# Moving linear attention's query side from before the edge loop to node blocks behind it, in a graph layer on one Trainium2 core

**Profile.** The page is one execution under the profiler, slowest core; times in us unless marked ns, Lnnn a source line. Parts: engine busy times, 40 slices in busy tenths (PEclk is TensorE's granted clock), DMA queues, the critical chain, the costliest instruction groups (busy, mean ns, idle before and its releaser), DMA issues.

```text
span 1208.1 us, 17903 instructions
## 1 busy us (share of the span) xinstructions
PE 986.6 (82%) x4694; PEld 731.8 (61%) x4695; DVE 761.3 (63%) x1614; ACT 581.4 (48%) x1344; POOL 486.0 (40%) x515
## 2 busy tenths in 40 slices
PE   3999999999697697887777787777777737998798
PEld 2877777777354575665656565656566412433587
DVE  3622222224699267878888877878788885777233
ACT  2234343432323366666666656666665015774143
POOL 3100000003474207777777767777775051333000
PEclk9799999999798669899999989999999868999599
DMA  8122222222331315445454545454552100000011
GB/s 263 47 108 107 107 107 107 107 107 108 102 103 36 117 37 180 140 148 158 141 178 138 177 125 177 141 174 141 157 162 78 35 18 0 0 0 1 1 52 54
DMA packets 42400, 125.10 MB, mean 104 GB/s; under 512 B 9731, under 2 KB 21249, under 8 KB 35842
## 3 DMA queue, kind: packets, MB, share of 16 engines
q0 software_dynamic: 20288, 57.31, 17.2%
q1 hardware_dynamic: 18366, 64.28, 13.7%
q10 hardware_dynamic: 3716, 3.15, 0.8%
HBM read 93.16 MB, written 31.55 MB: 103 GB/s over the span
## 4 chain that ended last, share of the span: by engine, by line
PE 57%; DVE 25%; issue 6%; ACT 5%; DVEq 4%; POOL 2%; SPq 1%; DMA 0%; ACTq 0%; POOLq 0%
PE bank L801 15%; PE bank L895 10%; DVE arena L1260 5%; PE bank L866 5%; PE bank L880 4%; PE bank L1057 4%; PE bank L790 3%; DVE work L1220 3%; DVE arena L1251 3%; DVE work L1182 3%; DVE work L1229 2%; DVEq L51 2%; PE bank L977 2%; PE bank L984 2%; ACT work L670 2%
## 5 line engine op out<-in xcount | busy, mean ns | idle before, releaser
L441 POOL DMA_INDIRECT arena<-table,idxT x416 | 400.0, 961 | 200.8 <-issue 116.4
L1260 DVE TENSOR_TENSOR arena<-arena,bank 128x264 f32 x416 | 177.8, 427 | 73.0 <-PE bank L895 59.9
L895 PE MATMUL bank<-arena,weights 128*128 128x264 f32 x576 | 165.7, 422 | 40.1 <-DVE arena L1260 25.2
L801 PE MATMUL bank<-arena,spare 128*128 128x264 f32 x800 | 190.2, 392 | 7.1 <-ACT arena L527 7.1
L801 PEld LDWEIGHTS bank<-arena,spare 128*128 128x128 f32 x800 | 149.6, 192 | 31.2 <-ACT arena L527 7.5
L895 PEld LDWEIGHTS bank<-arena,weights 128*128 128x128 f32 x576 | 104.3, 201 | 63.5 <-DVE arena L1260 30.1
L866 PE MATMUL bank<-adst,work 128*128 x832 | 112.1, 293 | 18.4 <-issue 18.4
L1154 DVE COPY arena<-bank 128x264 f32<-128x264 f32 x100 | 43.2, 432 | 131.6 <-PE bank L801 131.6
L1251 DVE TENSOR_TENSOR arena<-arena,bank 128x1024 f32<-128x1024 f32 x104 | 124.8, 1202 | 1.7 <-ACT arena L624 1.1
L866 PEld LDWEIGHTS bank<-adst,work 128*128 128x128 f32 x832 | 108.0, 210 | 27.1 <-issue 26.1
L429 POOL TENSOR_TENSOR x_sb<-x_sb,bproj_b 128x6400 f32<-128x6400 f32 x1 | 13.7, 13698 | 253.8 <-PE bank L783 253.8
(11 more groups left out here) (268 smaller groups left out, 1512.4 us busy)
## 6 DMA issues: line engine op xcount, KB each, us to landing
dst_bc<-dstl SPq DMA_DIRECT2D x26, 1024.0 KB, 5.3
table<-arena SPq DMA_DIRECT2D x25, 1056.0 KB, 3.9
arena<-table,idxT POOLq DMA_INDIRECT x416
x_sb<-in_x SPq DMA_DIRECT2D x1, 3072.0 KB
out<-spare SPq DMA_DIRECT2D x24, 128.0 KB
arena<-in_L_gnn_W ACTq DMA_DIRECT2D x1, 2048.0 KB
tiles<-arena SPq DMA_DIRECT2D x1, 1032.0 KB, 5.8
weights<-in_L_mix_Wkv ACTq DMA_DIRECT2D x1, 512.0 KB
```

Source lines behind the costliest of these rows:

```text
L441: g.indirect_dma_start(rows[:, g_ % 3, t, :], None, table_rows, bass.IndirectOffsetOnAxis(idxT[:, k:k + 1].bitcast(U32), 0)).then_inc(S(f" ...
L801: ins = mm(pb[2 + r % 2][:, 0:ROW], xnT[:, s, c, :], w_t[:, c, r, :], start=(c == 0), stop=(c == FC - 1))
L895: mm(sums[(u * SG + t) % 3][:, 0:ROW], oh[mo][:, t, :], rows[:, slot, t, :], start=True, stop=True).then_inc(S("msg_ps"), 1)
L1260: tt(at, at, sums[(u * SG + t) % 3][:, 0:ROW], ALU.add).wait_op(S("acc_added"), added_before, "sem-ge").then_inc(S("acc_added"), 1)
```

**Starting point.**

- Median of 3 runs: 1207.72 us (1205.84 to 1208.54)
- Profiled execution: 1210.42 us, span 1208.1 us
- Busy, share of the span: TensorE 986.6 us (82%), VectorE 761.3 (63%), ScalarE 581.4 (48%), GpSimd 486.0 (40%)
- Mean granted TensorE clock: 0.927 of full speed

**Reference program.**

```python
xn = _layernorm(x)
x = x + gnn(xn, ...) + mix(xn, ...)
x = x + ffn(_layernorm(x), ...)

# gnn: per type r a table h_all[r, n] = W[r] xn[n]; per edge e and head h
scores = leaky(h_src . attn_src + h_dst . attn_dst)
w = exp(scores - amax[dst]);  w = w / segment_sum(w, dst)[dst]
out = segment_sum(h_src * w, dst)

# mix: linear attention over all nodes
q, k = elu(xn Wq) + 1, elu(xn Wk) + 1
context = k^T v;  k_sum = k.sum(nodes)          # per head
attn = (q context) / maximum(q . k_sum, 1e-6)
out = attn Wproj + bproj

# ffn: softmax over 64 slices per head, attention between slices, and back to the nodes
```

**Modification.** The loop of node blocks now stores `xnT` of every block to DRAM, so `acc` has its space for itself and is zeroed at the start. The preparation of the first edge groups (`brk_sum`, `tyoh`, the first one-hot matrices) goes between the first table blocks. The edge loop follows the table. The query side comes behind the loop in node blocks: the kept `xnT` and the weights are read back, the context and the key sums are one matrix (`ctxk`, 132 columns), and the division is made with the nodes on the partitions, which then needs a transpose per block. GpSimd alone divides and adds the edge sums, five blocks at a time; VectorE adds a block's projection after that and takes the block's statistics at once.

The diff, cut to its core:

```diff
@@ sync
+            def store_rows(b, s):
+                sp.wait_ge(S("xnT_ready"), b + 1)
+                sp.dma_start(xnT_d.ap()[ds(b * P, P), :], xnT[:, s, :, :].rearrange("p c n -> p (c n)")).then_inc(S("xnT_stored"), 16)
...
+            sp.wait_ge(S("msg_ps"), 3 * SG + (NSG - 2) * SG)
+            sp.wait_ge(S("mix_stored"), 32)
+            for k, to in enumerate((wqT, wprojT)):
+                sp.dma_start(to.rearrange("p c k -> p (c k)"), mix_d.ap()[k * P:(k + 1) * P, :]).then_inc(S("ld_mix"), 16)
+            sp.wait_ge(S("xnT_stored"), 16 * NB)
+            load_xq(0)
+            load_xq(1)
...
+            for qn in range(2, NCH):
+                load_xq(qn)
@@ gpsimd
+            g.memset(arena2[:, :], 0.0).then_inc(S("acc_zeroed"), 1)
             pool.wait_ge(S("xnT_ps"), NB)
             pool.wait_ge(S("bcast_done"), 1)
             g.tensor_tensor(x_sb[:, :, :], x_sb[:, :, :], bproj_b[:, :].unsqueeze(1).to_broadcast([P, NB, F]), ALU.add).then_inc(S("x_biased"), 1)
...
-            for g_ in range(2):
+            for g_ in range(NSG):
                 gather(g_)
-            pool.wait_ge(S("q_ps"), FC * (NCH + 1))
-            g.memset(arena2[:, :], 0.0).then_inc(S("acc_zeroed"), 1)
-            for g_ in range(2, NSG):
-                gather(g_)
 
             pool.wait_ge(S("rden_ready"), 1)
-            at = acc[:, DVE_BLOCKS:NB, 0:F].rearrange("p b (h d) -> p b h d", h=H)
-            own.link(g.tensor_tensor(at, at, rden[:, DVE_BLOCKS:NB, :].unsqueeze(3).to_broadcast([P, NB - DVE_BLOCKS, H, D]), ALU.mult))
-            g.tensor_tensor(x_sb[:, DVE_BLOCKS:NB, :], x_sb[:, DVE_BLOCKS:NB, :], acc[:, DVE_BLOCKS:NB, 0:F], ALU.add).then_inc(S("x2_ready"), 1)
+            for b in range(0, NB, XG):
+                at = acc[:, b:b + XG, 0:F].rearrange("p b (h d) -> p b h d", h=H)
+                own.link(g.tensor_tensor(at, at, rden[:, b:b + XG, :].unsqueeze(3).to_broadcast([P, XG, H, D]), ALU.mult))
+                g.tensor_tensor(x_sb[:, b:b + XG, :], x_sb[:, b:b + XG, :], acc[:, b:b + XG, 0:F], ALU.add).then_inc(S("gnn_added"), 1)
@@ scalar
-            act.wait_ge(S("proj_taken"), NB + 1)
-            square_dst(0)
-            dst_one_hots(0)
+            act.wait_ge(S("ctx_ps"), 1)
             stage_sums(0)
...
+            def elu_parts(qn):
+                n = width(qn)
+                for c in range(FC):
+                    act.wait_ge(S("q_ps"), qn * FC + c + 1)
+                    s_.activation(qT[:, qn % 2, c, 0:n], pb[c][:, 0:n], ACT.Relu).then_inc(S("qrelu_ready"), 1)
+                    if qn > 0:
+                        act.wait_ge(S("q_ready"), (qn - 1) * FC + c + 1)
+                    s_.activation(q_exp[:, c, 0:n], pb[c][:, 0:n], ACT.Exp).then_inc(S("qexp_ready"), 1)
+
+            def take_turned(b):
+                act.wait_ge(S("attT_ps"), b + 1)
+                s_.activation(attT_lin[:, b % 2, :, :].rearrange("p c n -> p (c n)"), pb[4 + b % 2][:, 0:FC * P], ACT.Copy).then_inc(S("attT_ready"), 1)
@@ tensor
+            def queries(qn):
+                n, k = width(qn), min(4, NB - qn * 4)
+                pe.wait_ge(S(f"xq_here{qn % 2}"), sum(min(4, NB - q * 4) for q in range(qn % 2, qn + 1, 2)) * 16)
+                for c in range(FC):
+                    pe.wait_ge(S("q_ready"), max(qn - 1, 0) * FC + (c + 1 if qn else 0))
+                    for f in range(FC):
+                        ins = mm(pb[c][:, 0:n], wqT[:, f, c * P:(c + 1) * P], xq[qn % 2][:, f, 0:n], start=f == 0, stop=f == FC - 1)
+                    ins.then_inc(S("q_ps"), 1)
+
+            def attend(b):
+                m, at = last_block(b), b % 4 * P
+                pe.wait_ge(S("q_ready"), (b // 4 + 1) * FC)
+                if b >= 2:
+                    pe.wait_ge(S("att_scaled"), b - 1)
+                for c in range(FC):
+                    ins = mm(pb[2 + b % 2][0:m, c * (P + 4):(c + 1) * (P + 4)], qT[:, b // 4 % 2, c, at:at + m], ctxk[:, c, :], start=True, stop=True)
+                ins.then_inc(S("att_ps"), 1)
+
+            def turn_over(b):
+                m = last_block(b)
+                pe.wait_ge(S("att_scaled"), b + 1)
+                if b >= 2:
+                    pe.wait_ge(S("attT_ready"), b - 1)
+                for c in range(FC):
+                    ins = tr(pb[4 + b % 2][:, c * P:c * P + m], att_lin[0:m, b % 2, c * P:(c + 1) * P], ident[0:m, 0:m])
+                ins.then_inc(S("attT_ps"), 1)
+
+            def project(b):
+                m = last_block(b)
+                pe.wait_ge(S("attT_ready"), b + 1)
+                pe.wait_ge(S("lin_added"), b + 1)
+                for c in range(FC):
+                    ins = mm(pb[6 + b % 2][0:m, 0:F], attT_lin[:, b % 2, c, 0:m], wprojT[:, c, :], start=c == 0, stop=c == FC - 1)
+                ins.then_inc(S("lin_ps"), 1)
...
+            for b in range(NB + 2):
+                if b < NB:
+                    if b % 4 == 0 and b // 4 + 1 < NCH:
+                        queries(b // 4 + 1)
+                    attend(b)
+                if 1 <= b <= NB:
+                    turn_over(b - 1)
+                if b >= 2:
+                    project(b - 2)
+            pe.wait_ge(S("sw_summed"), 1)
 
             for c in range(FC):
-                mm(pb[4 + c][:, :], ctx_bd[:, 0, :], iota_row[:, :], start=True, stop=False, skip_group_check=True)
+                mm(pb[4 + c][:, :], ctxk[:, 0, 0:P], iota_row[:, :], start=True, stop=False, skip_group_check=True)
@@ vector
             def block_work(b, s):
-                dve.wait_ge(S("xnT_ready"), b + 1)
-                cp(xnT_all[:, :, ds(b * P, P)], xnT[:, s, :, :]).then_inc(S("xnT_kept"), 1)
                 dve.wait_ge(S("v_ready"), b + 1)
...
+            def elu(qn):
                 for c in range(FC):
+                    n = width(qn)
                     dve.wait_ge(S("qexp_ready"), qn * FC + c + 1)
...
+                    stt(qT[:, qn % 2, c, 0:n], q_exp[:, c, 0:n], 1.0, qT[:, qn % 2, c, 0:n], ALU.min, ALU.add).then_inc(S("q_ready"), 1)
+
+            def scale_att(b):
+                m, s = last_block(b), b % 2
+                dve.wait_ge(S("att_ps"), b + 1)
+                if b >= 2:
+                    dve.wait_ge(S("attT_ps"), b - 1)
+                parts = pb[2 + s][0:m, 0:FC * (P + 4)].rearrange("p (c k) -> p c k", c=FC)
+                own.link(ts(den_lin[0:m, s, :, :], parts[:, :, P:P + 4], 1e-6, None, ALU.max))
+                own.link(v.reciprocal(den_lin[0:m, s, :, :], den_lin[0:m, s, :, :]))
+                tt(att_lin[0:m, s, :].rearrange("p (c h d) -> p c h d", c=FC, d=D), parts[:, :, 0:P].rearrange("p c (h d) -> p c h d", d=D),
+                   den_lin[0:m, s, :, :].unsqueeze(3).to_broadcast([m, FC, P // D, D]), ALU.mult).then_inc(S("att_scaled"), 1)
+
+            def add_lin(b):
+                m = last_block(b)
+                dve.wait_ge(S("lin_ps"), b + 1)
+                dve.wait_ge(S("gnn_added"), b // XG + 1)
+                tt(x_sb[0:m, b, :], x_sb[0:m, b, :], pb[6 + b % 2][0:m, 0:F], ALU.add).then_inc(S("lin_added"), 1)
+                dve.wait_ge(S("lin_added"), b + 3)
+                own.link(v.bn_stats(bn6[:, b, :], x_sb[:, b, :]))
+                own.link(v.bn_aggr(mv[:, b, :], bn6[:, b, :]))
...
+            elu(0)
+            for b in range(NB + 2):
+                if b < NB:
+                    scale_att(b)
+                    if b % 4 == 1 and b // 4 + 1 < NCH:
+                        elu(b // 4 + 1)
+                if b >= 2:
+                    add_lin(b - 2)
+            ts(rstd[:, :], mv[:, :, 1], LN_EPS, None, ALU.add).then_inc(S("stats"), 1)
```

More of the change, by code:

```diff
@@ L80, in build @@
     dstl_d = nc.dram_tensor("dstl", (KC * P, P), F32)
+    xnT_d = nc.dram_tensor("xnT_kept", (NB * P, FC * P), F32)
+    mix_d = nc.dram_tensor("mix_kept", (2 * P, FC * F), F32)
     table_rows = table_d.ap()
@@ L194, in build @@
         vones = mixing([P, 2, FC, P + 1])
-        ctx_bd = sb("ctx_bd", [P, FC, P])
-        ks_bd = sb("ks_bd", [P, FC, P])
+        ctxk = sb("ctxk", [P, FC, P + 4])
         ctx_sb = sb("ctx_sb", [P, FC, P + 1])
[L198 to L205, removed]
+        spread = mixing([P, 1024])
+        qT = arena[:, L0 + 2048:L0 + 4096].rearrange("p (s c n) -> p s c n", s=2, c=FC)
+        q_exp = spare[:, 0:FC * 512].rearrange("p (c n) -> p c n", c=FC)
+        att_lin = sb("att_lin", [P, 2, FC * P])
+        attT_lin = sb("attT_lin", [P, 2, FC, P])
+        den_lin = sb("den_lin", [P, 2, FC, 4])
         bproj_r, bout_r = kphi[0:1, 0, :], kphi[0:1, 1, :]
-        iota_i = qT0[:, 0, :].bitcast(I32)
-        spread = attT[:, :, :].rearrange("p c n -> p (c n)")
+        iota_i = kmin[:, :, :].rearrange("p s f -> p (s f)").bitcast(I32)
         SLOTS = 18
@@ L230, in build @@
         below = edging([P, P])
+        ohT = edging([P, SG, P])
         wT = edging([P, P])
@@ L285, in build @@
         FFN_SMALL = 8 + INNER // P
-        DVE_BLOCKS = 16
-        NCH = FULL * P // 512
+        XG = 5
+        PEEL = 6
```

(140 more changed lines are left out.)

149 lines of the change are left out of this document (30 added, 119 removed).

**Predicted.** The prediction saw the kernel doing one thing at a time between table and edge loop, with gathering filling GpSimd inside the loop. Sum: 1207.7 - 82 + 4 + 43 + 3 = 1176 us, range 1154 to 1197.

**Outcome.** Change in run time: -1.3%.

| | before | after |
|---|---|---|
| Median | 1208.13 us (4 runs, 1205.84 to 1209.37) | 1192.97 us (4 runs, 1188.11 to 1193.39) |
| Ratio | | 0.9867, 95% interval 0.9838 to 0.9897 |
| Span of the profiled execution | 1208.1 us | 1191.2 us |
| Busy TensorE, VectorE, ScalarE, GpSimd | 986.6, 761.3, 581.4, 486.0 us | 981.4, 716.9, 573.7, 492.7 us |

The kernel is 1.3% faster. The timeline of the kernel after at the end of the table answers to the earlier trace rows; columns as there.

What follows compares the result with a forecast made beforehand.

Steps and rivals of the forecast that it cites:

- The loop's start: Edge loop's first rows: following the gathers moves the start from 418.94 to about 343 us; 82 us taken off in all.
- the VectorE copy held up by GpSimd's bias addition: Before the table's end: a 10 us copy goes, about 7 us of which delayed the table's end.
- The loop itself: Inside the edge loop: gathering fills GpSimd (16 in 20 us) and the prefetched lead is gone; 4 us given back.
- The node blocks: Query side behind the loop, 25 blocks: 9.7 + 25 x 2.5 = 72 us to the statistics, 43 us more than before.
- the way to a slower kernel: Behind the loop: VectorE held behind GpSimd's long operations, blocks over 4 us each, 117 us, 1220 us in all; slower 0.05.
- the lower clock that the forecast named for a slower kernel: Node blocks: TensorE at its lower clock, together with VectorE held up, would give 1220 us; slower 0.05.
- Zeroing behind the blocks: After the node blocks: zeroing the slice banks, now behind them, adds 3 us.

**Why the prediction was right, and which terms were off.**

**The main cause.** Linear attention's query side costs less behind the edge loop than in front of it. Left out of the kernel before (with 75 writes in its stead that only move the loop's code; without them VectorE stood still at the loop's ways back and the kernel took 1194.38 us), the time fell to 0.9396 of that kernel, so there it cost 73 us; left out of the kernel after, the time fell from 0.9867 to 0.9388, so here it costs 58 us. The difference of 15 us is the gain of 1.3%; from the intervals of the three ratios I estimate it to be good to about 10 us either way. Without the query side the two kernels take the same time, 1139.29 and 1138.49 us, so the rest of the change shows neither gain nor cost. In front of the loop the gathers of the first two groups ran beside it: without the query side the loop started 82.5 us earlier and took 14.1 us longer. Behind the loop GpSimd's 28 us of dividing and adding edge sums run beside it: these and the statistics take 29.8 us alone and 81.4 with the blocks, so the blocks add 51.6. The stage is about as long at either place, 82.5 and 81.4 us; what runs beside it is worth 14.1 us in front and 29.8 behind.

**The loop's start: right.** The forecast had the loop's first score rows 82 us earlier, since only the gathers of the first group had to land; they came 83.0 us earlier, at 335.96 us. Of this, 4.8 us are an earlier first gather, where the forecast had about 7 for the VectorE copy held up by GpSimd's bias addition. The first group had landed 21.7 us after the first gather (314.30 to 335.96), where the forecast had 24. That the two errors of 2 us cancel is luck.

**The loop itself: too small.** The forecast gave back 4 us for the lost lead of the gathers (before, two groups lay ready when the loop began). The profile after shows +10.7 us between the first and last score rows, and 2.9 more at its end, where VectorE works 0.9 us more and the granted clock was 0.80 instead of 0.91. The lead is part of it: ScalarE waits 4.25 us for the second group's rows. In three kernels with the same loop (the kernel after with the exponential in PSUM, with the queries split, and without the query side) the first two turns took 44.2 to 44.5 us instead of 38.5, and the loop 517.4 to 517.6 us, 6 more than before; there the first two turns account for the whole difference. The profile after has more turns at a lower clock, four of over 23 us where these have one or two: in the window from 400 to 420 us the granted clock was 0.74 on average, between the levels of 2.4 and 1.2 GHz, and the turns from 398.8 us on took 24.5 and 23.9 us instead of 20.4. How many such turns there are differs between the traces; why they fall where they do stays open.

**The node blocks: 72 us forecast, 81.4 measured, by two wrong terms that partly cancel.** The first is GpSimd. The forecast took 9.7 us per five blocks from its two operations before, 8.30 and 9.10 us for 2304 elements; measured were 5.3 us for the first five, and 28 us for all 25 instead of 48. The old rows held waits, which VectorE's rows of the kernel before show beside them (timeline behind its loop):

```profile
969.92 4.42 DVE L1328 TENSOR_TENSOR arena<-arena,work 128x4096 f32<-128x4096 f32 x1
...
974.38 8.18 DVE L1329 TENSOR_TENSOR x_sb<-x_sb,arena 128x4096 f32<-128x4096 f32 x1
```

VectorE's first operation ended at 974.34; GpSimd's, recorded from 969.97, ended at 978.27, 3.9 us later. VectorE's second, recorded from 974.38, ended at 982.56, 4.3 us after that; GpSimd's second, recorded from 978.35, ended at 987.45, 4.9 us after that. The four took turns, and each row holds the wait for the one before. So the split of the edge sums saved nothing in the end: the four took 17.5 us, and the statistics, 10 us, came behind them, 29.6 us in all; GpSimd alone, with the statistics beside it, took 29.8 us.

The second is VectorE. The forecast named its being held up behind GpSimd only as the way to a slower kernel, and took about 2.5 us per block without it. It happened in part: the elu reads two inputs from SBUF, and its first two pairs took 6.19 and 4.83 us instead of 1.28, each ending about 0.6 us after an operation of GpSimd. With the exponential read from PSUM each took 0.69 us beside GpSimd, and the stretch behind the loop fell from 81.4 to 75.6 us. VectorE's other operations of the blocks read at most one input from SBUF and were not held (the addition 0.41 us, the statistics 0.43). One input from SBUF is not safe in every case: the copy that the forecast named took 10.00 us in the kernel before, from 295.27 us on, and ended 0.2 us after GpSimd's bias addition; its other 24 times it took about 0.3.

```profile
285.32 0.28 DVE L1145 COPY arena<-spare 128x256 f32 x1
...
291.41 13.70 POOL L429 TENSOR_TENSOR x_sb<-x_sb,bproj_b 128x6400 f32<-128x6400 f32 x1 [253.81 <-PE bank L783]
```

The Trainium skill, page "SBUF — State Buffer", section "SBUF: two separate sides", says that a VectorE operation with two SBUF inputs and a GpSimd operation that reads SBUF exclude each other for a whole instruction; the rows of both kernels agree. The other part of the miss is the pace: 11.46 us for four blocks, 2.87 each instead of 2.5. VectorE works for all but 2.6 us of the 11.46 and waits for TensorE in these; TensorE was busy for 54.3 of 64 us. Its granted clock was 0.97, so the lower clock that the forecast named for a slower kernel did not come about. Splitting the queries in two halves shortened four blocks to 10.85 us and the stretch by 1.5 us.

**Zeroing behind the blocks: right in sign, smaller.** The forecast had 3 us for the slice banks; all that follows the statistics took 209.2 us instead of 208.5.

**The sum.** The terms were -82 + 4 + 43 + 3 = -32 us; measured were -83.0 + 13.6 + 51.8 + 0.7 = -16.9 us in the traces. The direction held, because the start is the largest term and came out right; the two costs that pay for it, loop and blocks, were together 18 us too small. So the gain, 15 us, is half of the forecast one, and 1192.97 us lies 4 us inside the forecast's upper end of 1197: the range held narrowly.

**What to carry to other kernels.**

When a serial stage is moved, price what it hides where it stands and what will run beside it where it goes: here it was worth 15 us of a stage that cost 73. Where two engines' rows overlap in time and one ends as the other starts in earnest, read the ends and not the durations before pricing either alone. VectorE work that is to run beside GpSimd went unheld here when it took an input from PSUM. When code is removed from a kernel with a long loop, look at the instruction queue and at "issue" waits before the difference is put down to the work that was removed.

**What the runs showed of the hardware that was not expected.**

Where a loop's code lies can cost 55 us. With the query side left out of the kernel before, VectorE's edge loop (291 instructions a pass, by the records of the trace) began behind 180 instructions instead of 262. VectorE then stood still for 4.0 to 5.0 us at its ways back, 6 times and 26.0 us in all, and the instruction queue carried 47 packets instead of 17. TensorE idled behind each stop and its granted clock then went to 0.50 (1.2 GHz); such turns took 27.9 to 31.0 us instead of 20.4, the loop 574.4 us, and the whole kernel 1194.38 us. With 75 one-column writes ahead of the loop, which moved it to 255, the queue carried 17 packets, the stops were under 1 us, the loop took 525.6 us and the kernel 1139.29 us. Which places are free of stops was not measured beyond these: the loop of the kernel after begins behind 227 and has none either. The Trainium skill, page "Runtime: NRT & Kernel Launch", section "Instruction fetch mechanics", says that a taken branch to a target outside the two pages held forces a fetch before execution goes on; the packets and stops agree with that, and these runs give the price here.
